# Stage seams of an eight-stage network: the output norm of the last batch in two parts, ternary weights in halves, the first mix moved

## The diff under test

- The output norm of batch 7 is split at the start of a stage: statistics in `begin_vector`, multiplication in a new `settle_vector`, and GpSimd likewise (`invert`, then `add` in `settle_gpsimd`). Stages 4, 6 and 7 call the two parts one after the other.
- Input statistics of batches 1 to 6 of a stage wait for the adds of batches 0 to 6 of the stage before, no longer for those of batch 7.
- Stage 1: each weight matrix has its own scale, and is made in two halves on VectorE. The first product waits for the first half of W1, the fifth for the second, the second product for W2. `settle_vector` follows the four halves. The casts of batch 0's rows come between the two absolute sums on ScalarE.
- Stage 2: the clearing of `SD` moves from VectorE to GpSimd, statistics come ahead of the constants, and the waits for the constants move from the start of TensorE's and ScalarE's streams to where they are first used.
- Stages 3 and 5: on VectorE the order becomes statistics of batch 1, mix of batch 0, multiplication of batch 1, settle. On TensorE the transposes of batch 1 follow the r product of batch 0, and those of batch 2 follow its k product.

```diff
--- before.py
+++ after.py
@@ -101,7 +101,8 @@
             if self.g.last is None:
                 eng.wait_ge(self.g.x_loaded, 16 * (NB - 1))
             else:
-                eng.wait_ge(self.g.last.added, NB * TT + TT)
+                early = isinstance(n, int) and n < NB - 1
+                eng.wait_ge(self.g.last.added, (NB - 1 if early else NB) * TT + TT)
         for t in range(TT):
             ve.bn_stats(self.st[:, t, :], self.x_tile(n, t)).then_inc(self.stats, 1)
         for t in range(TT):
@@ -158,18 +159,12 @@
 
         self.y = self.o if in_place else s.sb(tag + "out_y", [P, TT, E])
 
-    def finish_vector(self, eng):
-
-        def source(t):
-            return self.o[:, t, :]
+    def row_tile(self, t):
+        return self.o[:, t, :]
+
+    def stay(self):
+
         self.y = self.o
-        self.statistics(eng, NB - 1, source, None, 0)
-        self.normalise(eng, NB - 1, source)
-
-    def finish_gpsimd(self, eng):
-
-        self.y = self.o
-        self.gpsimd(eng, NB - 1)
 
     def vector(self, eng, i, source, ready, per):
 
@@ -236,13 +231,21 @@
         if self.last is None:
             self.into.vector(eng, 0, first=True)
         else:
-            self.last.finish_vector(eng)
+            self.last.statistics(eng, NB - 1, self.last.row_tile, None, 0)
+
+    def settle_vector(self, eng):
+        if self.last is not None:
+            self.last.normalise(eng, NB - 1, self.last.row_tile)
 
     def begin_gpsimd(self, eng):
         if self.last is None:
             self.into.gpsimd(eng, 0)
         else:
-            self.last.finish_gpsimd(eng)
+            self.last.invert(eng, NB - 1)
+
+    def settle_gpsimd(self, eng):
+        if self.last is not None:
+            self.last.add(eng, NB - 1, 0, TT)
 
     def ahead_vector(self, eng):
...
@@ -786,23 +789,31 @@
         def _(eng):
             ve = nc.vector
 
-            def limits():
-
-                eng.wait_ge(sum_ready, 1)
-                ve.tensor_scalar(half[:, :], psH[0][:, 0:2], 1.0 / (E * FF), 1e-8, ALU.mult,
+            def limits(m):
+
+                eng.wait_ge(sum_ready, m + 1)
+                ve.tensor_scalar(half[:, m:m + 1], psO[m][:, 0:1], 1.0 / (E * FF), 1e-8, ALU.mult,
                                  ALU.max).then_inc(limit, 1)
-                eng.wait_ge(limit, 1)
-                ve.tensor_scalar(minus_half[:, :], half[:, :], -0.5, None, ALU.mult).then_inc(limit, 1)
-                eng.wait_ge(limit, 2)
-                ve.tensor_scalar(half[:, :], minus_half[:, :], -1.0, None, ALU.mult).then_inc(limit, 1)
-                eng.wait_ge(limit, 3)
-
-            def make_ternary(m):
+                eng.wait_ge(limit, 5 * m + 1)
+                ve.tensor_scalar(minus_half[:, m:m + 1], half[:, m:m + 1], -0.5, None, ALU.mult).then_inc(limit, 1)
+                eng.wait_ge(limit, 5 * m + 2)
+                ve.tensor_scalar(half[:, m:m + 1], minus_half[:, m:m + 1], -1.0, None, ALU.mult).then_inc(limit, 1)
+                eng.wait_ge(limit, 5 * m + 3)
+
+            def halves(v, m, j):
+
                 if m:
-                    eng.wait_ge(w_ready, 1)
-                ve.tensor_scalar(below[:, :], raw[m], minus_half[:, m:m + 1], None, ALU.is_lt).then_inc(limit, 1)
-                eng.wait_ge(limit, 4 + m)
-                ve.scalar_tensor_tensor(tern[m][:, :], raw[m], half[:, m:m + 1], below[:, :],
+                    return v.rearrange("p (a n) -> p a n", a=2)[:, j, :]
+                return v.rearrange("p (c n) -> p c n", c=EC)[:, :, j * (FF // 2):(j + 1) * (FF // 2)]
+
+            def make_ternary(m, j):
+                if m:
+                    eng.wait_ge(w_ready, 2)
+                v = halves(raw[m], m, j)
+                ve.tensor_scalar(halves(below[:, :], m, j), v, minus_half[:, m:m + 1], None,
+                                 ALU.is_lt).then_inc(limit, 1)
+                eng.wait_ge(limit, 5 * m + 4 + j)
+                ve.scalar_tensor_tensor(halves(tern[m][:, :], m, j), v, half[:, m:m + 1], halves(below[:, :], m, j),
                                         ALU.is_gt, ALU.subtract).then_inc(w_ready, 1)
 
             def rest_of_x(n):
@@ -853,10 +864,14 @@
             ve.memset(o[:, 0, 0:1], 0.0).then_inc(o_taken, 2)
             g.begin_vector(eng)
             eng.wait_ge(g.weights[w["sem"]], w["count"])
-            limits()
-            make_ternary(0)
+            limits(0)
             rest_of_x(0)
-            make_ternary(1)
+            make_ternary(0, 0)
+            make_ternary(0, 1)
+            limits(1)
+            make_ternary(1, 0)
+            make_ternary(1, 1)
+            g.settle_vector(eng)
             body(0, False, True)
             with eng.Fori(1, NB - 1) as i:
                 body(i, True, True)
@@ -873,6 +888,7 @@
         def _(eng):
             z.gpsimd_start(eng)
             g.begin_gpsimd(eng)
+            g.settle_gpsimd(eng)
             a.gpsimd(eng, 1)
             with eng.Fori(1, NB - 1) as i:
                 a.gpsimd(eng, i + 1)
...
@@ -898,11 +914,10 @@
                     eng.wait_ge(act_ready, i * FT + f + 1)
                     nc.scalar.copy(h_hi[:, f, :], h_act[:, f % RING, :]).then_inc(h_hi_ready, 1)
             eng.wait_ge(g.weights[w["sem"]], w["count"])
-            for m in range(2):
-                if m:
-                    eng.wait_ge(abs_ready, 1)
-                nc.scalar.activation(absw[:, :], raw[m], ACT.Abs, accum_out=abs_sum[:, m:m + 1]).then_inc(abs_ready, 1)
+            nc.scalar.activation(absw[:, :], raw[0], ACT.Abs, accum_out=abs_sum[:, 0:1]).then_inc(abs_ready, 1)
             round_x(0)
+            eng.wait_ge(abs_ready, 1)
+            nc.scalar.activation(absw[:, :], raw[1], ACT.Abs, accum_out=abs_sum[:, 1:2]).then_inc(abs_ready, 1)
             each_batch(eng, body)
 
         @block.tensor
@@ -929,21 +944,26 @@
             def body(i, more):
                 eng.wait_ge(x_ready, i * EC + EC)
                 for f in range(FT + AHEAD):
+                    if f == FT // 2:
+                        eng.wait_ge(w_ready, 2)
                     if f < FT:
                         first_product(i, f)
                     if f == FT - 2 and more:
                         a.tensor(eng, i + 1)
                     if f == AHEAD:
+                        eng.wait_ge(w_ready, 4)
                         eng.wait_ge(o_taken, i * 2 + 2)
                     if f >= AHEAD:
                         mm = second_product(i, f - AHEAD)
                 mm.then_inc(o_psum, 1)
 
             a.tensor(eng, 0)
-            eng.wait_ge(abs_ready, 2)
             eng.wait_ge(ones_ready, 1)
-            nc.tensor.matmul(psH[0][:, 0:2], ones[:, :], abs_sum[:, :], start=True, stop=True).then_inc(sum_ready, 1)
-            eng.wait_ge(w_ready, 2)
+            for m in range(2):
+                eng.wait_ge(abs_ready, m + 1)
+                nc.tensor.matmul(psO[m][:, 0:1], ones[:, :], abs_sum[:, m:m + 1], start=True,
+                                 stop=True).then_inc(sum_ready, 1)
+            eng.wait_ge(w_ready, 1)
             each_batch(eng, body)
...
@@ -1340,15 +1362,15 @@
                 if more:
                     convolve(i + 1, 1)
 
+            g.begin_vector(eng)
             eng.wait_ge(g.weights[w["sem"]], w["count"])
             ve.memset(x_pad[:, :, 0:TAPS - 1], 0.0).then_inc(const, 1)
-            ve.memset(SD[:, :, :, :, :], 0.0).then_inc(const, 1)
             ve.memset(dt_parts[:, :].bitcast(F32), 0.0).then_inc(const, 1)
             ve.memset(xnT[:, :, 0:1], 0.0).then_inc(const, 1)
             ve.tensor_copy(onehot[:, :], w["onehot"][:, :]).then_inc(const, 1)
             eng.wait_ge(const, 7)
             ve.tensor_scalar(negA[:, :], expA[:, :], -1.0, None, ALU.mult).then_inc(negated, 1)
-            g.begin_vector(eng)
+            g.settle_vector(eng)
             step_sizes(0)
             dt_rest(0)
             totals(0)
@@ -1426,7 +1448,9 @@
 
             z.gpsimd_start(eng)
             gp.memset(dtT[:, :], 0.0).then_inc(const, 1)
+            gp.memset(SD[:, :, :, :, :], 0.0).then_inc(const, 1)
             g.begin_gpsimd(eng)
+            g.settle_gpsimd(eng)
             scale_inputs(0)
             products(0)
             body(0, False, True)
@@ -1458,6 +1482,9 @@
                 sc.activation(S["ln"][:, :], S["w1"][:, :], ACT.Ln).then_inc(dt_act, 1)
                 for p in range(1, NPAIR):
                     sc.copy(Bt[:, p, :], take(front(n, B + p), B + p)[:, :]).then_inc(moved, 1)
+                if isinstance(n, int) and n == 0:
+                    eng.wait_ge(const, 7)
+                    eng.wait_ge(negated, 1)
                 ps = take(front(n, DTT), DTT)
                 sc.copy(dt_parts[0:HS, :], ps[0:HS, :]).then_inc(dt_hi, 1)
                 sc.copy(dtT[0:HS, :], ps[0:HS, :]).then_inc(moved, 1)
@@ -1497,8 +1524,6 @@
 
             eng.wait_ge(g.weights[w["sem"]], w["count"])
             sc.activation(expA[:, :], w["A_log"][:, :], ACT.Exp).then_inc(const, 1)
```

(25 more changed lines are left out.)

## What the kernel has to compute

```python
x = x + _layernorm(_L0_attn_ref(_layernorm(x, axis=-1), ...), axis=-1)   # stage 0, windowed attention
x = x + _layernorm(_L0_ffn_ref(_layernorm(x, axis=-1), ...), axis=-1)    # stage 1, ternary MLP
x = x + _layernorm(_L1_attn_ref(...), axis=-1)                           # stage 2, state space
x = x + _layernorm(_L1_ffn_ref(...), axis=-1)                            # stage 3, RWKV channel mix
x = x + _layernorm(_L2_attn_ref(...), axis=-1)                           # stage 4, distance attention
x = x + _layernorm(_L2_ffn_ref(...), axis=-1)                            # stage 5, RWKV channel mix
x = x + _layernorm(_L3_attn_ref(...), axis=-1)                           # stage 6, angular attention
x = x + _layernorm(_L3_ffn_ref(...), axis=-1)                            # stage 7, spiking MLP
...
def _ternary(w):                                     # stage 1, once for W1 and once for W2
    scale = jnp.maximum(jnp.mean(jnp.abs(w)), 1e-08)
    w_t = jnp.clip(jnp.round(w / scale), -1.0, 1.0)
    return w + jax.lax.stop_gradient(w_t - w)
...
xr = mu_r * x + (1.0 - mu_r) * x_prev                # stages 3 and 5
xk = mu_k * x + (1.0 - mu_k) * x_prev
r = jax.nn.sigmoid(jnp.einsum('btc,dc->btd', xr, W_r))
k = jnp.einsum('btc,dc->btd', xk, W_k)
k_act = jnp.square(jax.nn.relu(k))
out = r * jnp.einsum('btc,dc->btd', k_act, W_v)
```

## The kernel as it stood

| | |
|---|---|
| time, median of 3 runs | 2430.94 us (2429.84 to 2433.71) |
| the profiled execution's own time | 2432.34 us |
| its span | 2430.6 us |
| busy TensorE / VectorE / ScalarE / GpSimd | 2169.0 / 1713.8 / 1057.4 / 959.3 us |
| TensorE busy share of the span | 89% |
| TensorE idle before its first ternary product (L914), one place | 10.93 us, ended by VectorE's `tern` |
| TensorE idle before the transposes L131, in two places | 18.0 us, ended by VectorE's `xn` |
| TensorE idle before stage 2's transposes L1530 | 7.6 us, ended by VectorE's constants |

### One profiled run, no edit

One profiled execution on the slowest core, in us unless ns is written; L12 is line 12 of the kernel. 1 busy time (PEld: TensorE's weight loads), 2 busy tenths in 40 slices (PEclk: granted clock), 3 DMA queues, 4 the chain that ended last, 5 costly groups with the idle time before them and its releaser, 6 DMA issues. The chain is left out here.

```text
span 2430.6 us, 55136 instructions
## 1 busy us (share of the span) xinstructions
PE 2169.0 (89%) x20914; PEld 1482.5 (61%) x20914; DVE 1713.8 (71%) x3759; ACT 1057.4 (44%) x1655; POOL 959.3 (39%) x845
## 2 busy tenths in 40 slices
PE   6998787899999999988889999969899999989995
PEld 4776676466656666666644544537567667666663
DVE  3666777577977787777868878769755555556887
ACT  3444554344344434424456666645333333333331
POOL 0122132455645564562312223223566555550111
PEclk9998898899999999999989999979999999999998
DMA  4000000000000000000000000010100000000000
GB/s 132 1 0 27 25 0 14 1 2 3 3 2 2 2 3 2 2 3 22 8 6 1 0 0 0 1 39 1 35 1 0 0 0 0 0 1 9 17 17 26
DMA packets 21602, 24.88 MB, mean 10 GB/s; under 512 B 3648, under 2 KB 20032, under 8 KB 21184
## 3 DMA queue, kind: packets, MB, share of 16 engines
q1 hardware_dynamic: 21440, 22.50, 2.9%
HBM read 18.30 MB, written 4.19 MB: 9 GB/s over the span
## 5 line engine op out<-in xcount | busy, mean ns | idle before, releaser
L2003 DVE TENSOR_SCALAR l_wts<-l_psS,l_k_norm 128x384 f32<-128x384 f32 (+3 forms) x512 | 242.9, 544 | 73.2 <-PE l_psS L2254 72.6
L205 POOL TENSOR_TENSOR out_rs<-out_ve,minus_half 128x4 f32<-128x4 f32 x64 | 70.4, 1100 | 483.2 <-DVE out_ve L190 483.2
L1520 PE MATMUL l_psT<-l_xnT,arena 128*128 128x512 f32 x512 | 234.3, 606 | 0.0
L2508 POOL TENSOR_TENSOR l_kv_lo<-l_kv,l_kv_hi 128x1024 fp32r<-128x1024 f32 x64 | 151.8, 2378 | 119.9 <-ACT l_kv_hi L2557 119.8
L124 POOL TENSOR_TENSOR in_rs<-in_ve,minus_half 128x4 f32<-128x4 f32 x64 | 72.9, 1139 | 289.3 <-DVE in_ve L111 289.1
L2143 ACT ACTIVATE l_wts<-l_wts,l_decay 128x1280 f32<-128x1280 f32 x128 | 166.2, 1359 | 6.8 <-DVE l_wts L2003 6.7
L1520 PEld LDWEIGHTS l_psT<-l_xnT,arena 128*128 128x128 f32 x512 | 95.3, 192 | 107.2 <-issue 93.9
L2068 POOL TENSOR_SCALAR_AFFINE_SELECT l_wts<-l_wts 128x512 f32<-128x512 f32 (+1 forms) x96 | 72.9, 789 | 184.9 <-ACT l_wts L2143 184.9
L212 POOL TENSOR_TENSOR x<-x,l_out_y 128x256 f32 (+1 forms) x172 | 129.2, 780 | 29.4 <-DVE l_out_y L196 29.4
L1581 PEld LDWEIGHTS l_psL<-l_Ct,l_Bt 64*64 64x64 f32 x6144 | 101.8, 136 | 54.2 <-issue 49.9
L2557 ACT CAST l_kv_hi<-l_kv 128x1024 fp32r<-128x1024 f32 x64 | 67.0, 1046 | 150.4 <-DVE l_kv L2432 150.1
(11 more groups left out here) (311 smaller groups left out, 5360.4 us busy)
## 6 DMA issues: line engine op xcount, KB each, us to landing
x<-x_dram SPq DMA_DIRECT2D x8, 512.0 KB, 7.0
arena<-l_W_dram SPq DMA_DIRECT2D x4, 1024.0 KB, 8.5
out_dram<-x SPq DMA_DIRECT2D x8, 512.0 KB, 2.9
arena<-l_W_in_dram SPq DMA_DIRECT2D x1, 2056.0 KB, 7.9
arena<-l_W_V_dram SPq DMA_DIRECT2D x1, 1024.0 KB, 5.1
arena<-l_W_O_dram SPq DMA_DIRECT2D x1, 1024.0 KB, 7.5
arena<-l_Wq_dram SPq DMA_DIRECT2D x2, 256.0 KB, 3.7
arena<-l_Wk_dram SPq DMA_DIRECT2D x2, 256.0 KB, 3.9
```

Of the source, the lines that this page charges most:

```text
L1520: mm = te.matmul(ps[:, :], w["W_in"][:, c, cols:cols + P], xnT[:, c, 1:T + 1], start=c == 0, stop=c == EC - 1)
L2003: ins = ve.tensor_scalar(wts[:, f, 4 * par + k, cols(t)], psS[n % RING][:, T_COL[t][0] - first:T_COL[t][0] - first + T_COL[t][1]], k_norm[ ...
L2508: nc.gpsimd.tensor_tensor(kv_lo[t % 3][:, half, :, :], kv[n % 2][:, :, :], kv_hi[t % 3][:, half, :, :].bitcast(F32), ALU.subtract).then_in ...
```

## Forecast, written ahead of the run

TensorE was taken to bound the kernel, busy 89% of the span, waiting for VectorE at stage starts. Gains of 3.1 + 2.7 + 5.6 = 11.4 us off 2430.9 gave 2419.5 us, range 2413 to 2425.

## Timing with the edit

Change in run time: -0.48%.

| | before | after |
|---|---|---|
| time, median | 2430.94 us (2429.84 to 2433.71, 4 runs) | 2418.27 us (2414.62 to 2424.52, 4 runs) |
| ratio to before, 95% interval | | 0.9952 [0.9933, 0.9971] |
| profiled execution, its own time / span | 2432.34 / 2430.6 us | 2424.52 / 2422.8 us |
| busy TensorE | 2169.0 us | 2175.1 us |
| busy VectorE | 1713.8 us | 1713.9 us |

The kernel became 12.7 us faster by the medians. The profiled execution of after is the slowest of its four runs, so its span is only 7.8 us shorter; the stages show why.

A forecast was written before the change was run, and what follows sets the result against it.

The forecast's parts named there:

- the largest of its three terms: Stages 3 and 5: r product about 6.6 us earlier, ScalarE's third evacuation carrying the start-up; 2.8 us each, 5.6 us in both.
- the ternary term: Stage 1: weight halves let the first product start 7 us earlier, the second at about 255 instead of 258.10; gain 2.7 us.
- the state-space term: Stage 2: without the wait for constants the transposes start as the block opens, about 420.3 instead of 423.43 us; gain 3.1 us.
- this loss: Stage 1: the gain of 2.7 us is less if the clock falls while TensorE idles there again; no size given.
- The seams with nothing given: Stages 4, 6 and 7: the settle's two parts still follow each other, so no gain was given.
- The steady order of the batches: Slower side: batches lock into a worse phase, 2 us per batch over eight, 2436 us; slower by over 0.2% had chance 0.03.

## Review

### Why the prediction was right, and where it was wrong

**The whole.** 2419.5 us was predicted, in a range of 2413 to 2425 us; 2418.27 us was measured. The main cause is the order of VectorE's work at the start of the two mix stages, 5.4 us: with the new order in these two stages alone the kernel took 2424.10 us, ratio 0.9968 [0.9956, 0.9981], and with VectorE's (and GpSimd's) old order put back in them they took 114.19 and 115.01 us instead of 108.1 to 109.5. Over all profiles, by their means: each of the two mix stages 111.4 to 108.7 us (-2.7, four samples against eight), the ternary stage 182.7 to 179.9 us (-2.9, two profiles against six), the state-space stage 682.1 to 677.3 us (-4.7, two profiles against five). That is 13.0 us; the medians differ by 12.7 us. The sum of the prediction came out near, in part by luck: the largest of its three terms holds in size, the ternary term came about in another way, and the state-space term names a wait whose removal was worth 0.03 us at the stage's end.

**The mixes: the size right, the limit mostly wrong.** The prediction gave 2.8 us each, because the third evacuation on ScalarE (its third set of copies from PSUM, for batch 2) was said to carry the start-up. The size was 2.7 us. But in the kernel before, this evacuation had itself waited 1.17 us for VectorE's mix. VectorE stood idle four times, 4.06 us in all, for GpSimd's inverse roots and its adds; after it waits once, 1.13 us, since statistics and mix stand in these gaps. In the first two traces batch 2's norm, ScalarE's third evacuation and the first output product all moved by the same 3.18 us. With TensorE's old order put back the two stages took 108.04 and 108.09 us, and ScalarE waited 2.53 us for VectorE's mix. With VectorE's old order put back they took 114.19 and 115.01 us. The r product of batch 0 did start 7.0 us earlier (6.6 was predicted), and that earlier start was not what the stage gained. How much the early statistics, the earlier mix and the later settle each give was not measured apart.

In one respect ScalarE does carry it, and the prediction did not charge this: with TensorE's new order the transposes of batch 1 stand behind the r product, which ran in part at half clock. With the new order in the mix stages alone this product took 6.73 us instead of 5.22, ScalarE's second and third evacuations came 1.5 and 1.3 us later, and the stage took 109.54 us. TensorE's new order is thus no part of the gain; over four kernels it cost about 0.6 us a stage (108.7 against 108.1 us).

**The ternary stage: the size right, the reason wrong.** The prediction took 2.7 us from making the ternary weights in halves: a first product 7 us earlier, the second one about 3 us earlier. The trace has them 8.7 and 4.3 us earlier in the block, and the stage is 2.7 us shorter (2.9 by the means). With TensorE made to wait for both whole matrices again, and VectorE's order left new, the stage took 179.95 us: the halves' early start is worth nothing. It makes TensorE idle 3.52 us in the middle, and the stretch behind that has half clock; of the second product's 2.65 us of lead 0.2 us was left at the end of batch 0. The prediction named this loss as a possibility and did not charge it. What remains is the order on VectorE: the wait for GpSimd and the settle, 1.12 + 2.20 us, no longer stand ahead of the matrices, whose last half was ready 13.0 us after the block's start instead of 15.2. That this is the source is argued from these rows; no run puts the settle alone back. The stage's time at half clock also fell, from 41.4 and 42.5 us to 35.6 to 39.7 us, and how much of the 2.9 us that is stays open.

**The state-space stage: the wait named was not the gain.** 3.1 us were predicted, from the wait for the constants, and were to last to the stage's end. At the first step of the step sizes 3.3 us were won in every profile with the changed stage. But with the waits for the constants put back, and all else new, the first step came 2.9 us later and the stage took 676.59 us. Beside a profile of the changed stage with its half clock at the same places (676.56 us) the 2.9 us had shrunk to 1.5 us at the transposes of `dt`, to 0.5 us at batch 0's output and to 0.03 us at the end. The first part of this loss shows in the rows: the sixteen products in between took 10.00 us started early and 8.52 us started late, since the half clock ended at the same place, 12.2 us into the block. What then made the stage 4.7 us shorter by the means is open: the clearing of `SD` and the settle moved too, and the clock differed. If half of the time at half clock is taken off beyond the least one seen (53.1 us), the means are 677.6 and 675.3 us: 2.3 us, an estimate. In the first two traces alone the stage became 1.4 us shorter.

**The seams with nothing given.** The prediction gave nothing to stages 4, 6 and 7. Right for stage 7, 256.74 to 256.82 us in all profiles. Stage 6 looked 1.3 us shorter in the first comparison, but took 441.65 us, the shortest of all, when the statistics waited for the last adds again: the earlier statistics are not its source. Stage 4 lay between 403.41 and 406.95 us without a pattern by kernel. The steady order of the batches that the prediction feared, 2 us worse a batch, did not come.

**What the single profile hid.** The profiled execution of after gained only 7.8 us of span. Stage 0, with the same order of work in all kernels, took 219.53 to 226.72 us, and the granted clock goes with it. Its window (length, busy time of TensorE's matmuls, its weight loads, VectorE, ScalarE and GpSimd, granted clock, DMA share and rate) after, before, and in the shortest run, which had the state-space stage's old waits:

```profile
14.43:241.15 226.72, 213.85 (x3072) 161.09 (x3072) 134.05 (x397) 97.99 (x201) 36.59 (x45) 0.94 0.06 19
```

```profile
13.38:237.47 224.09, 211.23 (x3072) 158.71 (x3072) 134.00 (x397) 97.72 (x201) 36.50 (x45) 0.95 0.06 21
```

```profile
13.74:233.27 219.53, 206.66 (x3072) 156.02 (x3072) 134.03 (x397) 97.87 (x201) 36.57 (x45) 0.97 0.06 21
```

VectorE's busy time is the same to 0.1 us, TensorE's differs by 7.2 us. Summed from the clock records, stage 0 spent 27.3, 23.9 and 13.7 us at half clock: (226.72 - 219.53) / (27.3 - 13.7) = 0.53 us of length for each us at half clock, between the two outermost profiles. A straight line through all eight has 0.50, with single profiles up to 0.8 us off it. The Trainium skill, "TensorE: Matmul & The Clock Gate", section "Terms", puts the penalty at the throttled time multiplied by one minus the clock ratio, which is a half here. This case's 0.53 and 0.50 agree with it.

### What to carry to other kernels

At a stage's start, read the list of the engine that feeds all others and add up its waits for small results of another engine; independent work put into these waits was a gain that reached the end (2.7 us in each mix stage). An earlier start of the busiest engine is not a gain by itself: 2.9 us won at one place of the state-space stage were 0.03 us at its end, and 6.5 us in the ternary stage gave nothing. If that engine then idles again in the middle, the lower clock behind the gap can take back everything; a later start in one piece was as good here. So follow a shift to the end of the first batch before putting it into a sum. And compare stage by stage, over several profiles: stages that nobody changed differed here by up to 7 us between runs, more than half of the whole effect.

### What the runs showed of the hardware

- The same instruction order in stage 0 took 219.53 to 226.72 us over eight profiles, by how long TensorE was granted half clock in it (27.3 us in the longest, 13.7 us in the shortest). Over the whole program this time was 187.1 to 235.9 us.
- The rise to full clock in stage 2 came at 433.4 us in both first traces, although TensorE's products there started at 429.87 us in one and at 427.54 us in the other; the earlier ones simply took longer, 9.99 instead of 8.88 us.
- The same sixteen matmuls of the r product took 5.22 to 6.73 us in stage 3, by whether the half clock ended 8.5 or up to 11.6 us into the block.
- A GpSimd power on 128x4 values took 1.01 us (median 1.02, longest 1.51 in the kernel before), and VectorE stood 1.12 to 1.13 us for it in each of the three waits of stage 3's start: as long as nearly three single 128x256 passes of its own of 0.41 us.
